# Message products from 32 rows each, and message sums of seventeen terms

### What does this kernel compute?

```
edge_mats = (bond_features @ W_bond + b_bond).reshape(-1, 32, 32)
h = atom_features
for _ in range(4):
    msg = einsum('eij,ej->ei', edge_mats, h[nbr])
    agg = segment_sum(msg, dst, num_segments=n_atoms)
    h = gru_cell(agg, h, W_ih, W_hh, b_ih, b_hh)
x = layernorm(x + h)
```

### Which lines change?

Each of the four large products of a group takes only the 32 rows of the strip, and of the weights, that are not multiplied by zeros: `lhs[rows]` and `uw4[rows, j]`, so that the four products lie in four row tiles of TensorE, each in its own bank as before. Each signals for itself. The bias product is issued ahead of them instead of behind them.

ScalarE copies the bias product from PSUM into a seventeenth column beside the sixteen terms of each product, in two pieces of 64. VectorE's sums then run over 17 terms and write `y32` directly, and its addition of the bias product, with the waits around it, goes away. The buffers of the products grow from 1024 to 1088 elements, and their rows of 16 now stand 17 apart. The ScalarE streams of `start` and `dst` are threaded with these copies, group by group, as the other two engines were already.

```diff
--- before.py
+++ after.py
@@ -1743,10 +1743,11 @@
         i_src, i_dst, i_hs, i_hd = sem("i_src"), sem("i_dst"), sem("i_hs"), sem("i_hd")
         ld_bond, ld_uw = sem("ld_bond"), sem("ld_uw")
 
-        mg_mm, mg_v, mg_pr, mg_rd, mg_y = (sem(f"mg_{n}") for n in ("mm", "v", "pr", "rd", "y"))
+        mg_mm, mg_v, mg_pr, mg_rd, mg_b = (sem(f"mg_{n}") for n in ("mm", "v", "pr", "rd", "b"))
         hq = [stage[:, s * SB:(s + 1) * SB] for s in range(2)]
-        msum = work[:, 2 * SB + 1024:2 * SB + 1024 + P]
-        mprod = [alpha[:, 0:1024], work[:, 2 * SB:2 * SB + 1024]]
+        TERMS = BONDF + 1
+        mprod = [x_.rearrange("p (t i k) -> p t i k", t=2, k=TERMS)
+                 for x_ in (alpha[:, 0:64 * TERMS], work[:, 2 * SB:2 * SB + 64 * TERMS])]
         uw4 = uw.rearrange("p (q c) -> p q c", q=4)
         PB = 2 * QB
 
@@ -1754,35 +1755,41 @@
 
             mm = nc.tensor.matmul
             lhs = h[:, q * P:(q + 1) * P]
+            if m or b or q:
+                pe.wait_ge(mg_b, PB * EB * m + PB * b + 2 * q)
+            mm(ps[:, 7, 0:P], lhs, vb, start=True, stop=True).then_inc(mg_v, 1)
             for r in range(2):
                 pe.wait_ge(mg_pr, PB * EB * m + PB * b + 2 * q + r + 1)
-                for j in range(2):
-                    t = mm(ps[:, 3 + 2 * r + j, :], lhs, uw4[:, 2 * r + j, :], start=True, stop=True)
-                t.then_inc(mg_mm, 1)
-            pe.wait_ge(mg_y, QB * EB * m + QB * b + q + 1)
-            mm(ps[:, 7, 0:P], lhs, vb, start=True, stop=True).then_inc(mg_v, 1)
+                for j in range(2 * r, 2 * r + 2):
+                    rows = slice(XF * j, XF * j + XF)
+                    mm(ps[:, 3 + j, :], lhs[rows], uw4[rows, j, :], start=True, stop=True).then_inc(mg_mm, 1)
+
+        def msg_act_group(act, m, b, q):
+            act.wait_ge(mg_v, QB * EB * m + QB * b + q + 1)
+            for r in range(2):
+                if m or b or q:
+                    act.wait_ge(mg_rd, PB * EB * m + PB * b + 2 * q + r - 1)
+                nc.scalar.activation(mprod[r][:, :, :, BONDF],
+                                     ps[:, 7, 64 * r:64 * r + 64].rearrange("p (t i) -> p t i", t=2),
+                                     ACT.Identity).then_inc(mg_b, 1)
 
         def msg_dve_group(dve, m, b, q):
             v = nc.vector
             w = PB * EB * m + PB * b + 2 * q
-            u = QB * EB * m + QB * b + q
             for r in range(2):
-                dve.wait_ge(mg_mm, w + r + 1)
+                dve.wait_ge(mg_mm, 2 * (w + r) + 2)
+                if m or b or q:
+                    dve.wait_ge(mg_rd, w + r - 1)
                 v.tensor_tensor(
-                    mprod[r].rearrange("p (t i k) -> p t i k", t=2, k=BONDF),
+                    mprod[r][:, :, :, 0:BONDF],
                     ps[:, 3 + 2 * r:5 + 2 * r, :].rearrange("p t (i k) -> p t i k", k=BONDF),
                     bondv[:, bass.ds(b * BT + 4 * q + 2 * r, 2), :].unsqueeze(2)
                     .broadcast_to([P, 2, XF, BONDF]), ALU.mult).then_inc(mg_pr, 1)
             for r in range(2):
                 dve.wait_ge(mg_pr, w + r + 3)
-                v.tensor_reduce(msum[:, r * 64:(r + 1) * 64],
-                                mprod[r].rearrange("p (u k) -> p u k", k=BONDF), AX.X, ALU.add).then_inc(mg_rd, 1)
-            dve.wait_ge(mg_v, u + 1)
-            dve.wait_ge(mg_rd, w + 2)
-            v.tensor_tensor(y32[:, :, bass.ds(b * BT + 4 * q, 4)].rearrange("p f t -> p t f"),
-                            msum.rearrange("p (t f) -> p t f", f=XF),
-                            ps[:, 7, 0:P].rearrange("p (t f) -> p t f", f=XF), ALU.add).then_inc(mg_y, 1)
-            dve.wait_ge(mg_y, u + 2)
+                dve.wait_ge(mg_b, w + r + 1)
+                v.tensor_reduce(y32[:, :, bass.ds(b * BT + 4 * q + 2 * r, 2)].rearrange("p f t -> p t f"),
+                                mprod[r], AX.X, ALU.add).then_inc(mg_rd, 1)
 
         def start_sp(sp):
             sp.wait_ge(put_x1, ALL)
@@ -1825,19 +1832,27 @@
                 for p, (c, n) in enumerate(PARTS):
                     act.wait_ge(i_src, 2 * b + p + 1)
                     a(hs[:, b * SB + c:b * SB + c + n], ps[:, 2 * (b % 4) + p, 0:n], ACT.Identity).then_inc(i_hs, 1)
-            for b in range(EB):
+
+            def turned_dst(b):
                 for p, (c, n) in enumerate(PARTS):
                     act.wait_ge(i_dst, 2 * b + p + 1)
                     a(hd[:, b * SB + c:b * SB + c + n], ps[:, p, 0:n], ACT.Identity).then_inc(i_hd, 1)
 
+            turned_dst(0)
+            for b in range(EB):
+                for q in range(QB):
+                    msg_act_group(act, 0, b, q)
+                    if q == 1 and b + 1 < EB:
+                        turned_dst(b + 1)
+
         def start_dve(dve):
             dve.sem_inc(mg_pr, 2)
-            dve.sem_inc(mg_y, 1)
             dve.wait_ge(ld_bond, 16)
             dve.wait_ge(i_src, 2 * EB)
             for b in range(EB):
                 for q in range(QB):
                     msg_dve_group(dve, 0, b, q)
+            dve.wait_ge(mg_rd, PB * EB)
 
         ering = [stage[:, s * SB:(s + 1) * SB] for s in range(2)]
         etmp = stage[:, 2 * SB:3 * SB]
@@ -2113,19 +2128,30 @@
             s = ed
             a = nc.scalar.activation
 
-            def body(b, half, slot):
-                for p, (c, n) in enumerate(PARTS):
+            def gru(b, half, slot):
+                def parts(p):
+                    c, n = PARTS[p]
                     w = 2 * EB * m + 2 * b + p
-                    act.wait_ge(s["tr"], w + 1)
-                    a(e_at[p], ps[:, 0, 0:n], ACT.Identity).then_inc(s["at"], 1)
-                    act.wait_ge(s["mm"], 4 * w + 1)
-                    a(e_r[p], ps[:, 0, 0:n], ACT.Sigmoid, bias=dcol(D_BR)).then_inc(s["rz"], 1)
-                    act.wait_ge(s["mm"], 4 * w + 2)
-                    a(e_z[p], ps[:, 1, 0:n], ACT.Sigmoid, bias=dcol(D_BZ)).then_inc(s["rz"], 1)
-                    act.wait_ge(s["u"], w + 2)
-                    a(e_n[p], e_u[p], ACT.Tanh, bias=col(C_BIHN)).then_inc(s["n"], 1)
-
-            loop(act, EB, body)
+
+                    def turned():
+                        act.wait_ge(s["tr"], w + 1)
+                        a(e_at[p], ps[:, 0, 0:n], ACT.Identity).then_inc(s["at"], 1)
+
+                    def gates():
+                        act.wait_ge(s["mm"], 4 * w + 1)
+                        a(e_r[p], ps[:, 0, 0:n], ACT.Sigmoid, bias=dcol(D_BR)).then_inc(s["rz"], 1)
+                        act.wait_ge(s["mm"], 4 * w + 2)
+                        a(e_z[p], ps[:, 1, 0:n], ACT.Sigmoid, bias=dcol(D_BZ)).then_inc(s["rz"], 1)
+
+                    def new():
+                        act.wait_ge(s["u"], w + 2)
+                        a(e_n[p], e_u[p], ACT.Tanh, bias=col(C_BIHN)).then_inc(s["n"], 1)
+
+                    return [turned, gates, new]
+
+                return parts(0) + parts(1) + [None]
+
+            dst_msg(act, gru, lambda b, slot, q: msg_act_group(act, m + 1, b, q))
 
         def dst_dve(dve, m):
             s = ed
@@ -2152,6 +2178,7 @@
                 dve.sem_inc(s["h"], 2)
                 dve.sem_inc(s["free"], 2)
             dst_msg(dve, gru, lambda b, slot, q: msg_dve_group(dve, m + 1, b, q))
+            dve.wait_ge(mg_rd, PB * EB * (m + 2))
 
 
         x1s = ag
```

### What did one profiled run look like?

One profiled execution on the slowest core, in us unless ns is written; L12 is line 12 of the kernel. 1 busy time (PEld: TensorE's weight loads), 2 busy tenths in 40 slices (PEclk: granted clock), 3 DMA queues, 4 the chain that ended last, 5 costly groups with the idle time before them and its releaser, 6 DMA issues.

```text
span 5079.6 us, 40473 instructions
## 1 busy us (share of the span) xinstructions
PE 3739.8 (74%) x11390; PEld 1899.4 (37%) x11390; DVE 3565.5 (70%) x4357; ACT 1623.2 (32%) x2298; POOL 3138.4 (62%) x3159
## 2 busy tenths in 40 slices
PE   2699999747578872675788887787887888788650
PEld 2344444424243362442334333333333433333330
DVE  6666666159977713997577777798789689789840
ACT  0366666210066620003566665102111210311130
POOL 0477777774067777722777777763772775477176
PEclk9999999666589955567899998998998999899875
DMA  2122333432031153101211111301541551253000
GB/s 58 44 93 90 105 105 97 139 127 77 22 128 54 48 166 97 54 33 57 63 44 50 38 29 26 46 4 35 35 38 37 31 31 33 37 38 36 31 12 12
DMA packets 227191, 292.02 MB, mean 57 GB/s; under 512 B 93044, under 2 KB 160852, under 8 KB 222692
## 3 DMA queue, kind: packets, MB, share of 16 engines
q1 hardware_dynamic: 125460, 237.58, 13.9%
q0 software_dynamic: 101584, 52.75, 11.9%
HBM read 118.72 MB, written 139.27 MB: 51 GB/s over the span
## 4 chain that ended last, share of the span: by engine, by line
DVE 37%; PE 26%; POOL 15%; issue 14%; ACT 6%; DMA 2%; DVEq 1%; SPq 0%; ACTq 0%; POOLq 0%
PE ps L557 9%; DVE r L1778 8%; POOL r L2479 7%; POOL h_tab L2461 4%; POOL out L2461 4%; DVE alpha L1771 3%; DVE r L1171 3%; PE ps L1760 2%; DVE r L1209 2%; DVE stage L1180 2%; DVE r L1771 2%; DVE r L1695 2%; DVE r L1672 2%; PE ps L1157 2%; ACT r L1625 1%
## 5 line engine op out<-in xcount | busy, mean ns | idle before, releaser
L2479 POOL DMA_INDIRECT r<-agg_tab,small x588 | 569.3, 968 | 449.1 <-SPq L1884 251.7
L1760 PE MATMUL ps<-l,stage 128*128 128x512 f32 x1176 | 560.7, 621 | 108.9 <-DVE alpha L1771 108.9
L2453 POOL DMA_INDIRECT r<-x_tab,small x392 | 399.6, 1019 | 129.8 <-issue 128.4
L2479 POOL DMA_INDIRECT r<-x_in,small x392 | 397.6, 1014 | 127.2 <-issue 124.9
L1157 PE MATMUL ps<-wt,r 64*128 64x256 f32 x1568 | 362.6, 612 | 149.3 <-DVE stage L1180 125.9
L1546 PE MATMUL ps<-r,wt 128*128 128x512 f32 x496 | 293.4, 675 | 136.7 <-ACT r L1617 135.4
L2461 POOL DMA_INDIRECT h_tab<-r,small x196 | 208.7, 1065 | 261.6 <-ACTq L1359 199.4
L1760 PEld LDWEIGHTS ps<-l,stage 128*128 128x128 f32 x1176 | 224.1, 197 | 382.1 <-issue 250.1
L2461 POOL DMA_INDIRECT x_tab<-r,small x196 | 202.7, 1034 | 221.1 <-ACTq L1366 159.3
L1157 PEld LDWEIGHTS ps<-wt,r 64*128 64x128 f32 x1568 | 214.7, 294 | 295.9 <-DVE stage L1180 238.9
L1668 DVE TENSOR_TENSOR r<-r 128x512 f32<-128x512 f32 x248 | 172.0, 694 | 190.9 <-ACT r L1608 190.3
(11 more groups left out here) (368 smaller groups left out, 8642.3 us busy)
## 6 DMA issues: line engine op xcount, KB each, us to landing
h_tab<-r SPq DMA_DIRECT2D x49, 512.0 KB, 3.7
ht_dram<-r SPq DMA_DIRECT2D x14, 1792.0 KB, 6.1
r<-ht_dram SPq DMA_DIRECT2D x14, 1792.0 KB, 7.5
r<-x_in SPq DMA_DIRECT2D x49, 256.0 KB, 2.9
x_tab<-stage SPq DMA_DIRECT2D x49, 256.0 KB, 3.9
x1d_tab<-stage SPq DMA_DIRECT2D x49, 256.0 KB, 4.2
stage<-r SPq DMA_DIRECT2D x14, 896.0 KB, 4.9
r<-x1d_tab SPq DMA_DIRECT2D x49, 256.0 KB, 2.7
```

Of the source, the lines that this page charges most:

```text
L1760: t = mm(ps[:, 3 + 2 * r + j, :], lhs, uw4[:, 2 * r + j, :], start=True, stop=True)
L2453: nc.gpsimd.indirect_dma_start(rows(t), None, table, bass.IndirectOffsetOnAxis(ap=index(t), axis=0)).then_inc(done, 16)
L2479: nc.gpsimd.indirect_dma_start(rows(t), None, table, bass.IndirectOffsetOnAxis(ap=index(t), axis=0)).then_inc((got_even, got_odd)[t // BT ...
```

### How fast was the old version?

| | before |
|---|---|
| time, median of 3 | 5084.49 us |
| profiled execution: time, span | 5081.7 us, 5079.6 us |
| PE busy | 3739.8 us (74%) |
| VectorE (DVE) busy | 3565.5 us (70%) |
| ScalarE (ACT) busy | 1623.2 us (32%) |
| GpSimd (POOL) busy | 3138.4 us (62%) |
| chain that ended last | DVE 37%, PE 26%, POOL 15%, issue 14%, ACT 6% |
| mean granted TensorE clock | 0.858 |

### Faster or slower?

The kernel now needs 2.6% less time.

The changed kernel takes 4949.62 us (median of 4 runs, 4947.73 to 4956.21) against 5084.46 us: a ratio of 0.9738, 95% interval 0.9721 to 0.9755. The profiled execution has a span of 4948.7 us, 130.9 us shorter than before.

What follows compares the result with a forecast made beforehand. VectorE was taken to bound the kernel where the change acts. About 120 us removed less 30 us for longer sums gave 90 us; perhaps 10 us from TensorE made 100 us, so 4984 us, range 4945 to 5045 us.

Steps and rivals of the forecast that it cites:

- 90 us on VectorE: VectorE's net gain: about 120 us from dropping the bias addition, its idle time and the next product's wait, less 30 us.
- 10 us of waits for TensorE: Message products: if row tiles overlap, TensorE's 3.70 us of eight passes per group shrinks, giving back perhaps 10 us of waits.
- The copies on ScalarE: 392 small copies running under VectorE's products, on an engine busy 29 of 309 us, should cost nothing.
- the 10.7 us that the next message product waited for it: Behind VectorE's bias addition: 10.7 us of waiting removed, beside 74.6 us of addition and 35.0 us of idle time before it.
- the 30 us that was set: VectorE's 392 sums of 1208 ns: a seventeenth term adds at most 75 ns each, 30 us.
- the danger in the mild form: TensorE idling between groups may run at the lower clock: 1 to 2 us per block, likely and within the range.
- The strong form: Four gate products take 7 us instead of 3.5, delaying message products 8 to 10 us in 21 blocks: 5170 us.

### Why was the prediction right, and where its sum was off?

The kernel went from 5084.46 to 4949.62 us, 135 us, where 100 us were forecast; the time lies near the low end of the range.

The forecast had two gains, 90 us on VectorE and 10 us of waits for TensorE. The first was too small by some 43 us, and in place of the second the waits for TensorE grew by 5 us; the two errors point opposite ways and partly cancel.

**The cause was named rightly.** The prediction put the gain on VectorE: its addition of the bias product goes, and with it the waits on both sides. With the seventeenth term alone, and full 128-row products, the kernel took 4960.05 us, 119.9 us less than the kernel before on the same chip. With the row tiles alone it took 5083.64 us, a ratio of 1.0001 (0.9988 to 1.0014). The copies on ScalarE, which the prediction put at nothing, cost nothing: no wait of VectorE for them stands among its waits. So the main cause of the gain is that VectorE sums seventeen terms and no longer adds the bias behind two waits.

**The net on VectorE was mis-sized: 90 us in the prediction, about 133 us measured.** The message phases became 23.8 us (`start`) and 104.5 us (from the first `dst` product to the last) shorter, and VectorE's gain also had to cover 5.1 us more of waiting for TensorE's message products (38.9 before, 44.0 after, over both products of a group). Three things were off, and they come to about 41 us:
- Behind the addition, only the 10.7 us that the next message product waited for it were taken. In a `dst` group the next instruction can also be one of the GRU's; those waited 9.1 and 10.1 us for it, under the names of their own lines, which makes 19 us.
- A wait also takes away the overlap of neighbours on VectorE, which no column of idle time shows: instructions that took 1.21 us started 1.13 us apart when nothing lay between them. In 196 groups, 0.08 us each are 16 us.
- The longer sums cost less than the 30 us that was set: they started 1.19 us apart instead of 1.13, 24 us for 392 of them.

The waits of the first of these in the kernel before (total in us, times, longest):

```profile
DVE r L2018 <- DVE r L1782: 10.1, 36, 0.3
DVE r L2008 <- DVE r L1782: 9.1, 36, 0.3
```

That a wait with no work behind it costs this much was tested: one wait for VectorE's own last sum, put back into the changed kernel at the end of each group, took the time to 5001.68 us (ratio to the kernel before 0.9837 against 0.9738). It cost 0.13 us per group outside the loop (4.78 against 4.65 us) and 0.41 us inside (5.06 against 4.65 us), from one group's start to the next. The Trainium skill's page "VectorE: DVE Perf Modes", section "The DRAIN you can't avoid", measured eight copies with a semaphore after each at the same time as eight with a semaphore after the last alone. That is not what was added here: every sum signals its semaphore with and without the change, and what cost time is VectorE's wait for it.

**The 10 us that TensorE was to give back did not come against the kernel before.** The prediction expected the four tiles to overlap and so to shorten VectorE's waits for the message products. These waits are 44.0 us, against 38.9 us before. With the seventeenth term alone they grew to 51.9 us, so the tiles took back 7.9 us of what the faster VectorE had added. The tiles do overlap: below are the timelines of TensorE in the same group of a `dst` block, first with the seventeenth term alone, then with the whole change. L2106/L2107 there and L2107/L2108 here are the four gate products of the GRU, then comes the bias product (L1760), and then the message products in eight passes.

```profile
3631.47 1.02 PE L2106 MATMUL ps<-nst,wt 128*128 128x512 f32 x2
...
3634.90 0.38 PE L1760 MATMUL ps<-l,stage 128*128 128x128 f32 x2
3635.12 3.60 PE L1764 MATMUL ps<-l,stage 128*128 128x512 f32 x8
3638.56 1.02 PE L2110 MATMUL ps<-r,wt 128*128 x2
```

```profile
3631.40 2.07 PE L2107 MATMUL ps<-nst,wt 128*128 128x512 f32 x2
3633.27 1.59 PE L2108 MATMUL ps<-r,wt 128*128 x2
3634.70 1.02 PE L2107 MATMUL ps<-nst,wt 128*128 128x512 f32 x2
3635.56 1.02 PE L2108 MATMUL ps<-r,wt 128*128 x2
3636.41 0.38 PE L1760 MATMUL ps<-l,stage 128*128 128x128 f32 x2
3636.73 1.14 PE L1765 MATMUL ps<-l,stage 32*128 32x512 f32 x8
3637.80 1.12 PE L2111 MATMUL ps<-r,wt 128*128 x2
```

The message products hold TensorE 1.07 us instead of 3.44 (from their start to the next instruction's), 3.2 times faster. The Trainium skill's page "TensorE: Matmul & The Clock Gate", section "Part 3: Packing small matmuls — row/col tiling", gives 3.07 times for four row tiles. This trace comes near it. But the four gate products in front of them take 5.01 us instead of 3.43, because they begin at the lower clock level: the first takes 2.07 us at a granted clock of 0.50 (3631.4 to 3633.4 us), where with 128-row products it takes 1.02 us at 1.00. So the gates lose 1.58 us of the 2.37 us that the message products gain, and VectorE waits about as long for its two products either way, 1.62 us with the seventeenth term alone (the first fence) and 1.68 us with the whole change (the second):

```profile
3637.17 1.23 DVE L1782 TENSOR_TENSOR alpha<-ps,r 128x1024 f32<-128x1024 f32 x1 [1.13 <-PE ps L1764]
3638.88 1.23 DVE L1782 TENSOR_TENSOR r<-ps,r 128x1024 f32<-128x1024 f32 x1 [0.49 <-PE ps L1764]
```

```profile
3638.05 1.23 DVE L1783 TENSOR_TENSOR alpha<-ps,r 128x1024 f32<-128x1024 f32 x1 [1.68 <-PE ps L1765]
```

This is the danger in the mild form that the prediction named, 1 to 2 us per block. The strong form, gates at half speed that cost 8 to 10 us per block, did not come, since the clock rises again while the gates run: the third and the fourth take 1.02 us, and the granted clock is 1.00 from 3634.7 to 3639.0 us.

The 7.9 us come almost wholly from the first group of each `dst` phase. There VectorE waits 5.98, 3.56 and 3.46 us with the tiles, 13.0 us together. With the seventeenth term alone it waits 20.0 us there, less in the first phase (3.29 us) and more in the other two (8.23 and 8.50 us). Everywhere else the waits are 31.0 and 31.9 us. These are readings of one execution each. At the start of the second `dst` phase the eight passes of message products took 1.91 us with the tiles and 5.79 us without them. The waits there, first with the seventeenth term alone, then with the whole change:

```profile
3953.03 1.23 DVE L1782 TENSOR_TENSOR alpha<-ps,r 128x1024 f32<-128x1024 f32 x1 [7.39 <-PE ps L1764]
```

```profile
3950.36 1.23 DVE L1783 TENSOR_TENSOR alpha<-ps,r 128x1024 f32<-128x1024 f32 x1 [3.56 <-PE ps L1765]
```

With the seventeenth term in place the tiles are worth 10 us by the times (4960.05 against 4949.62 us, timed apart) and 17 us by the ratios to the kernel before (0.9771 against 0.9738), whose intervals touch at 0.9754 and 0.9755. How much more they would be worth at the full clock is not shown: issuing the products twice raised the granted clock from 0.72 to 0.85 in `dst`, but the added work raised the waits for TensorE from 44.0 to 103.0 us and the time to 5015.30 us, which doesn't separate the two.

### What carries over to other kernels?

On an engine that is busy nearly all the time, count what an instruction costs from start to start of its neighbours, with the waits on both sides and the overlap that they end, and look for those waits under every line that can come next. A small operation whose input is the result just in front of it is best folded into that one, or moved behind an independent instruction; here an addition of 0.38 us cost 0.82 us in a loop. Making an engine faster that doesn't bound the phase brings little; here TensorE also paid part of it back through its clock.

### What did the runs show of the hardware?

- A wait of VectorE for its own last result cost more inside the loop, where semaphore values come from registers, than outside: 0.41 against 0.13 us a group. The 18 pairs of neighbouring message groups of the `dst` phases that lie outside the loop took 4.78 us too, as in `start`, so the phase alone isn't the reason; but no GRU work runs beside them. Whether the registers are the reason was not tested.
- With the four products in row tiles the granted clock was 0.52 in `start`, nearly the lower of the two levels (1.2 of 2.4 GHz), and 0.71 to 0.72 in the stretches read of the first `dst` phase, with or without the seventeenth term; with 128-row products it was 0.98 to 1.00 in the same phases. TensorE showed as busy for 73 to 91% of these stretches in the kernels before and after, with the tiles alone and with the seventeenth term alone, so its busy share tells little of the work that it does.
- Sums of 17 terms that lie 17 apart, written with a stride, ran at the pace of their 1088 elements (1.19 us against 1.13 for 1024), with no further cost.
